# DLRM tower: Gram products quadrant by quadrant, dummies up to the first selection, and the last tile's chain in parts

### What is the reference?

```python
e = jnp.stack([tbl_f[ids[:, f]] for f in range(26)], axis=1)      # 512 x 26 x 128
sd = jnp.einsum('bfd,bd->bf', e, dense)                           # 26 products with the dense vector
ss = jnp.einsum('bfd,bgd->bfg', e, e)
pairs = ss[:, iu, ju]                                             # 325 pairs, f < g
z = jnp.concatenate([dense, sd, pairs], axis=1)
h = jnp.concatenate([z, dense], axis=1)                           # 607 columns
h = jnp.maximum(h @ W_top1 + b_top1, 0.0)                         # 512
h = jnp.maximum(h @ W_top2 + b_top2, 0.0)                         # 256
y = h @ W_top3                                                    # 1
```

### What was edited?

Within half a Gram the loops are exchanged: the samples of one group of 32 columns run in a row, sixteen of them, then those of the next. The opening's 91 short and 3 long dummies become 4 long ones, 4 more behind the first spreading of ids and 1 more behind the first high part. TensorE's order changes after that: quads 5 and 6 come behind the last selection, tile 2 is finished and tile 3's dense part of layer 1 is done before the last quad, and dummies stand in seven places. Of the last tile, the far pairs are picked by VectorE, and the transposes, copies and layer 1 of the pairs come in two parts. The DMA of the ids for the gathers is issued by ScalarE instead of SyncE. The lists of ScalarE and VectorE follow.

```diff
-WARM, PAD = 3, 91
+WARM, PAD, PAD_LAST = 4, 0, 14
...
-            sp.dma_start(ids_sb[:, :, :], ids).then_inc(ids_in, 16)
...
-                for g in range(half * GP // 2, (half + 1) * GP // 2):
-                    for s in range(4):
+                for s in range(4):
+                    for g in range(half * GP // 2, (half + 1) * GP // 2):
                         c = t * P + s * GP + g
                         last = nc.tensor.matmul(
                             ps[s * VP:(s + 1) * VP, GRAM * BANK + g * VP:GRAM * BANK + g * VP + COLS],
...
+            def transpose_last_pairs(part):
+
+                t = LAST
+                if part == 0:
+                    pe.wait_ge(picked_ready, 3 * t + 1)
+                    pe.wait_ge(pairs_kept, t)
+                else:
+                    pe.wait_ge(last_far_ready, 2)
+                for k in range(1) if part == 0 else range(1, KC):
+                    last = nc.tensor.transpose(last_pairs_place(k), picked[:, k * CR:(k + 1) * CR], ident[:, :])
+                last.then_inc(pairs_done, 1)
+
+            def last_layer1_pairs(part):
+                t = LAST
+                pe.wait_ge(pairs_kept, t + 1 + part)
+                for n in range(KH):
+                    for k in range(1) if part == 0 else range(1, KC):
+                        last = nc.tensor.matmul(h1_place(t, n), wp[0:CR, k, n * P:(n + 1) * P], pairs[0:CR, t % 2, k, :],
+                                                start=False, stop=(k == KC - 1 and n > 0))
+                    if part and n:
+                        last.then_inc(h1_done, 1)
...
-            keep_warm(PAD, VP, VP)
-            keep_warm(WARM)
-            for n in range(5):
-                spread_ids(n)
+            keep_warm(PAD, VP, VP, free=GRAM + 1)
+            keep_warm(WARM, free=GRAM + 1)
+            spread_ids(0)
+            keep_warm(4, free=GRAM + 1)
+            spread_ids(1)
+            pe.wait_ge(hi_ready, 1)
+            keep_warm(1, free=GRAM + 1)
             select(0)
-            for n in range(5, 8):
+            for n in range(2, 8):
                 spread_ids(n)
...
             transpose_quad(5)
-            select(8)
             transpose_quad(6)
-            select(9)
+            keep_warm(2, free=GRAM + 1)
+            gram_half(0, 0)
             transpose_quad(7)
-            select(10)
             layer1_dense(0)
             transpose_quad(8)
-            gram_half(0, 0)
             gram_half(0, 1)
-            transpose_quad(9)
+            keep_warm(4)
             gram_half(1, 0)
...
+            transpose_quad(14)
+            layer2(2)
+            layer3(2)
+            layer1_dense(3)
+            keep_warm(PAD_LAST, VP, VP)
+            keep_warm(4)
+            transpose_quad(15)
+            keep_warm(2)
+            gram_half(3, 0)
             gram_half(3, 1)
-            layer2(2)
-            transpose_pairs(3)
-            layer1_dense(3)
-            layer1_pairs(3, 0)
-            layer3(2)
-            layer1_pairs(3, 1)
+            keep_warm(5)
+            transpose_last_pairs(0)
+            transpose_last_pairs(1)
+            last_layer1_pairs(0)
+            last_layer1_pairs(1)
             last_layer2()
             layer3(3)
...
+            def pick_last_far():
+                dve.wait_ge(gram_kept, 2 * BT)
+                dst = picked[:, NEAR * RUN:PAIRS].rearrange("p (b w a) -> p b w a", b=2, w=FAR)
+                for b, first in enumerate(FAR_FIRST):
+                    src = gram[:, LAST % 2, first:first + FAR * (VP + 1)].rearrange("p (w a) -> p w a", w=FAR)[:, :, 0:FAR]
+                    dve.tensor_copy(dst[:, b, :, :], src).then_inc(last_far_ready, 1)
```

More of the change, by code:

```diff
@@ L157, in dlrm_tower @@
         picked_ready = sem("picked_ready")
+        last_far_ready = sem("last_far_ready")
         pairs_done = sem("pairs_done")
@@ L186, in h1_place @@
             if t == LAST and n == KH - 1:
-                return bank(TR + 1)[:, 0:P]
+                return bank(TR)[:, 0:P]
             return bank(H1_BANKS[n // 2])[:, n % 2 * P:(n % 2 + 1) * P]
@@ L192, in h2_place, with last_pairs_place @@
                 return bank(H2_BANK)[:, 0:P]
-            return bank(TR)[:, 0:P] if t >= LAST - 1 else bank(H1_BANKS[1])[:, 2 * P:3 * P]
+            return bank(GRAM + 1)[:, 0:P] if t == LAST else bank(H1_BANKS[1])[:, 2 * P:3 * P]
+        def last_pairs_place(k):
+            return bank(GRAM if k else Z_BANK)[0:CR, k * P:(k + 1) * P]
         HALF = (slice(0, SK // 2), slice(SK // 2, SK))
@@ L269, in select @@
                 if n:
-                    pe.wait_ge(hi_ready, splits(n))
                     pe.wait_ge(lo_ready, splits(n))
@@ L276, in select @@
                 for k in range(SK):
-                    if n == 0 and k % (SK // 2) == 0:
-                        pe.wait_ge(hi_ready, 1 + 2 * k // SK)
-                        pe.wait_ge(lo_ready, 1 + 2 * k // SK)
+                    if k % (SK // 2) == 0 and n == 0:
+                        pe.wait_ge(lo_ready, k // (SK // 2) + 1)
                     if k < VK:
@@ L307, in gram_half @@
                     if t == 0:
-                        pe.wait_ge(twice_kept, 1)
+                        pe.wait_ge(twice_kept, 2)
                         pe.wait_ge(sel_kept, len(SEL_GROUPS))
@@ L338, in layer1_dense @@
                     pe.wait_ge(h1_kept_dve, KH // 2 * t)
-                    if t < LAST:
-                        pe.wait_ge(h2_kept_dve, t)
+                    pe.wait_ge(h2_kept_dve, t)
+                if t == LAST:
+                    pe.wait_ge(quad_kept, len(GROUPS) - 1)
                 for n in range(KH):
@@ L343, in layer1_dense, with keep_warm @@
                                      start=(n % 2 == 0 or t == LAST and n == KH - 1), stop=False)
-            def keep_warm(n, rows=P, cols=B):
+            def keep_warm(n, rows=P, cols=B, free=Z_BANK):
                 for _ in range(n):
-                    nc.tensor.matmul(bank(Z_BANK)[0:rows, 0:cols], zeros[:, 0:rows], zeros[:, 0:cols],
+                    nc.tensor.matmul(bank(free)[0:rows, 0:cols], zeros[:, 0:rows], zeros[:, 0:cols],
                                      start=True, stop=True)
+            def transpose_last_pairs(part):
[17 more added lines that the diff above has]
+                        last.then_inc(h1_done, 1)
             def layer1_pairs(t, half):
@@ L352, in layer1_pairs @@
                 for n in range(half * KH // 2, (half + 1) * KH // 2):
-                    done = n % 2 == 1 or t == LAST and half == 1
                     for k in range(KC):
                         last = nc.tensor.matmul(h1_place(t, n), wp[0:CR, k, n * P:(n + 1) * P], pairs[0:CR, t % 2, k, :],
-                                                start=False, stop=(k == KC - 1 and done))
-                    if done:
+                                                start=False, stop=(k == KC - 1 and n % 2 == 1))
+                    if n % 2:
                         last.then_inc(h1_done, 1)
@@ L364, in layer2 @@
                     pe.wait_ge(y_kept, t)
-                if t == LAST - 1:
-                    pe.wait_ge(quad_kept, len(GROUPS))
                 for m in range(MH):
@@ L409, in _ @@
             select(2)
+            select(3)
             transpose_quad(1)
-            select(3)
+            select(4)
             transpose_quad(2)
-            select(4)
+            select(5)
             transpose_quad(3)
-            select(5)
             select(6)
+            select(7)
             transpose_quad(4)
-            select(7)
+            select(8)
+            select(9)
+            select(10)
             transpose_quad(5)
-            select(8)
             transpose_quad(6)
-            select(9)
+            keep_warm(2, free=GRAM + 1)
+            gram_half(0, 0)
             transpose_quad(7)
-            select(10)
             layer1_dense(0)
             transpose_quad(8)
-            gram_half(0, 0)
             gram_half(0, 1)
-            transpose_quad(9)
+            keep_warm(4)
             gram_half(1, 0)
             transpose_pairs(0)
-            transpose_quad(10)
+            transpose_quad(9)
             layer1_pairs(0, 0)
@@ L436, in _ @@
             layer2(0)
-            transpose_quad(11)
+            transpose_quad(10)
             transpose_pairs(1)
@@ L440, in _ @@
             layer1_dense(1)
+            layer1_pairs(1, 0)
+            transpose_quad(11)
+            layer1_pairs(1, 1)
             gram_half(2, 0)
-            layer1_pairs(1, 0)
-            layer1_pairs(1, 1)
+            layer2(1)
             gram_half(2, 1)
-            layer2(1)
             transpose_quad(12)
+            layer3(1)
+            layer1_dense(2)
             transpose_pairs(2)
             transpose_quad(13)
[L449 to L453, removed]
             layer1_pairs(2, 0)
             layer1_pairs(2, 1)
-            gram_half(3, 1)
-            layer2(2)
-            transpose_pairs(3)
```

(125 more changed lines are left out.)

### What does the profiler show before the change?

One profiled execution on the slowest core, in us unless ns is written; L12 is line 12 of the kernel. 1 busy time (PEld: TensorE's weight loads), 2 busy tenths in 40 slices (PEclk: granted clock), 3 DMA queues, 4 the chain that ended last, 5 costly groups with the idle time before them and its releaser, 6 DMA issues.

```text
span 112.6 us, 3618 instructions
## 1 busy us (share of the span) xinstructions
PE 98.9 (88%) x1584; PEld 81.6 (72%) x1585; DVE 58.3 (52%) x118; ACT 55.1 (49%) x98; POOL 71.8 (64%) x67
## 2 busy tenths in 40 slices
PE   5879999999999997689995774699999998599992
PEld 5548767788888884658784563597889896599890
DVE  4369999779999999697940012004300420025021
ACT  4089966899856984479303204320702084024302
POOL 2778877778789788878887777767776750000000
DMA  1899998545476399821112112221221120000000
GB/s 33 228 261 223 236 234 228 169 115 143 141 221 183 61 276 338 281 53 47 47 32 61 52 51 61 63 52 52 64 57 48 52 61 15 6 0 6 0 0 0
DMA packets 5446, 11.97 MB, mean 106 GB/s; under 512 B 1676, under 2 KB 2192, under 8 KB 5431
## 3 DMA queue, kind: packets, MB, share of 16 engines
q1 hardware_dynamic: 3510, 7.81, 24.7%
q0 software_dynamic: 1920, 3.94, 13.6%
HBM read 11.74 MB, written 0.00 MB: 104 GB/s over the span
## 4 chain that ended last, share of the span: by engine, by line
POOL 61%; issue 17%; PE 13%; DMA 4%; POOLq 1%; ACT 1%
POOL emb L248 61%; PE ps L355 5%; PE ps L315 2%; DMA emb<-in_tbl,ids_sb 2%; PE ps L369 2%; DMA ids_sb<-in_ids 2%; PE ps L383 1%; POOLq L77 1%; PE ps L393 1%; PE ps L342 1%; PE ps L300 0%; ACT vecs L512 0%; ACT h L542 0%; PE ps L326 0%; ACT y_sb L546 0%
## 5 line engine op out<-in xcount | busy, mean ns | idle before, releaser
L248 POOL DMA_INDIRECT emb<-in_tbl,ids_sb x60 | 71.1, 1184 | 19.4 <-issue 18.0
L649 DVE TENSOR_SCALAR onehot<-ids_all,row_no 125x512 fp32r<-125x512 f16 x77 | 33.1, 490 | 5.4 <-ACT ids_all L470 2.9
L288 PE MATMUL ps<-onehot,table_hi 125*128 125x512 f32 x77 | 32.4, 421 | 0.6 <-DVE table_lo L640 0.6
L289 PE MATMUL ps<-onehot,table_lo 125*128 125x512 f32 x77 | 31.4, 408 | 0.0
L288 PEld LDWEIGHTS ps<-onehot,table_hi 125*128 125x128 f32 x77 | 15.5, 201 | 4.7 <-ACT table_hi L480 1.3
L315 PE MATMUL ps<-vecs 128*32 128x28 f32 x1024 | 13.8, 196 | 4.6 <-issue 3.1
L289 PEld LDWEIGHTS ps<-onehot,table_lo 125*128 125x128 f32 x77 | 15.4, 200 | 2.9
L672 DVE TENSOR_SCALAR h<-ps,small_sb 128x128 f32<-128x128 f32 x8 | 2.5, 348 | 27.5 <-PE ps L355 27.5
L512 ACT ACTIVATE vecs<-ps 128x512 f32<-128x512 f32 (+1 forms) x16 | 9.2, 573 | 15.5 <-PE ps L300 15.5
L315 PEld LDWEIGHTS ps<-vecs 128*32 128x32 f32 x1024 | 11.3, 109 | 7.3 <-issue 5.0
L300 PE MATMUL ps<-ident,emb 128*128 128x128 f32 x60 | 9.6, 279 | 3.9 <-DMA emb<-in_tbl,ids_sb 3.8
(11 more groups left out here) (42 smaller groups left out, 75.9 us busy)
## 6 DMA issues: line engine op xcount, KB each, us to landing
part<-in_tbl SPq DMA_DIRECT2D x10, 448.0 KB
emb<-in_tbl,ids_sb POOLq DMA_INDIRECT x60, 3.4
wp<-in_w_pairs SPq DMA_DIRECT2D x1, 768.0 KB, 6.5
part<-in_tbl SPq DMA_DIRECT2D x10, 52.0 KB
part<-in_w_dense SPq DMA_DIRECT2D x1, 512.0 KB, 5.0
w_sb<-in_w SPq DMA_DIRECT2D x1, 512.0 KB, 5.1
part<-in_tbl SPq DMA_DIRECT2D x2, 224.0 KB
x_sb<-in_x SPq DMA_DIRECT2D x1, 256.0 KB, 6.7
```

The source lines that it names most:

```text
L248: pool.indirect_dma_start(out=emb[:, t, i, :], out_offset=None, in_=tables[GAT[i]], in_offset=bass.IndirectOffsetOnAxis(ap=ids_sb[:, t, GA ...
L288: nc.tensor.matmul(out, table_hi[0:SP, n % TB, k, :], hot, start=(k == 0), stop=False)
L289: nc.tensor.matmul(out, table_lo[0:SP, n % TB, k, :], hot, start=False, stop=(k == SK - 1)).then_inc(onehot_used, 1)
L649: dve.tensor_scalar(onehot[0:SP, c % OH, :], ids_all[0:SP, n, :], row_no[0:SP, k:k + 1], None, ALU.is_equal).then_inc(onehot_ready, 1)
```

### How fast was the old version?

| | before |
|---|---|
| median time | 114.43 us |
| time of the profiled execution | 114.43 us |
| its span | 112.6 us |
| busy: PE, PEld, DVE, ACT, POOL | 98.9, 81.6, 58.3, 55.1, 71.8 us |
| chain that ended last, by engine | POOL 61%, issue 17%, PE 13%, DMA 4% |
| Gram matmuls (L315), busy | 13.8 us in 1024 instructions |
| last gather issued; transposes of the last quad begin | 91.07 us; 93.7 us |

### Faster or slower?

Slower: a run takes 13.3% more time than it did.

The changed kernel took 131.71 us (median of 12 executions, 128.16 to 134.67) against 115.27 us for the kernel before on the same chips (113.02 to 117.53). The ratio is 1.133, with a 95% interval of 1.119 to 1.148; it leaves out the executions that a lower granted clock made slower (ten of the twelve of the changed kernel; the other two took 128.16 and 129.57 us), which is why it isn't quite that of the two medians. The kernel is slower by 13%, beyond the range that was forecast.

A forecast was written before the change was run, and what follows sets the result against it. TensorE was taken to bound the kernel; +6.4 (Gram) +3 (moved quads, dummies) -2.5 (opening) -1 (last tile) gave about +6 us, so 120.5 us, range 108.5 to 126.5.

The forecast's parts named there:

- The four groups therefore overlap: Gram before the change: samples alternating between four column groups start 10 ns apart, under the 25 ns of 28 columns alone.
- the Gram's term: Sixteen samples in a row in one column group: about 3.1 us per half Gram against 2.3 with waits; eight halves, +6.4 us.
- weight loads hide but matmuls queue: Opening's small dummies, all in one column group: 29 ns per 32 bf16 columns, taken as matmuls queueing while weight loads hide.
- the rest of the sum: Everything besides the Gram: +3 us, -2.5 us and -1 us.
- new dummies and moved transposes: Quads 5 and 6 behind the selections, fifteen long and fourteen short dummies, partly inside waits: +3 us.
- a faster opening: Dummies up to the first selection bring the faster pace earlier: -2 to -3 us of selections, -2.5 in the sum.
- the last tile's chain in parts: Near pairs transposed and multiplied while far ones are picked, tile 2 finished first: about 1 us saved after the last Gram.
- The other side: One-group Gram costs no more than before, TensorE keeps up with gathers, 6 us leave the tail: 109 us; chance faster 0.29.

### Why the prediction had the direction right and the size wrong

The forecast was 120.5 us, slower by 5%; the time was 131.71 us, slower by 13%.

**The main cause** is the order of the Gram's products. With sixteen in a row in one group of 32 columns, half a Gram takes 3.9 us instead of 1.3 to 2.0. The exchange of the two loops alone, in the kernel before, took the time from 113.56 to 125.95 us, 12.4 us; undoing it alone in the changed kernel brought 121.0 us, 7.4 us above the kernel before beside it instead of 16.4 us. With the samples in the changed order but the results put into the four groups in turn, a half took 1.8 to 1.9 us and the kernel 117.94 us. So products in different column groups overlap, and products in one group follow each other at a pace of their own: start by start the trace has 31 to 32 ns within a group, and less only where the group changes. A quarter of that is 8 ns, an estimate for four groups side by side; the fastest halves of the kernel before ran at 8.6 ns (1.29 us, less the 0.19 us of the last instruction, over 127 steps), the slower ones at up to 14. The Trainium skill, TensorEngine Tiling (Array Packing), Key Properties, has it that different tiles can load weights and multiply in parallel; the 1.8 against 3.9 us bear that out for tiles that differ in their columns only.

**What held.** TensorE was the bound: the loss went through to the time almost whole. "The four groups therefore overlap", read from an instruction every 10 ns, was right, and so was the conclusion that a row in one group gives it up; its premise, that 28 columns by themselves take 25 ns, was not shown by its rows, and the run with 14 columns speaks against it. That the waits for instructions would go was right as well: idle time before Gram matmuls fell from 4.6 to 0.6 us.

**The first step that failed is the size of the Gram's term: +6.4 us forecast, +13 us measured** (31.4 us busy and 0.6 idle against 13.8 and 4.6, which is 13.6 us; 12.4 us by the run of that edit alone). I scaled the 122 ns of a 128-column instruction of layer 1 down to 25 ns for 28 columns, as if its time were all columns, and forecast 3.1 us for half a Gram. It took 3.9 us, which is 30 ns for each instruction, and that didn't follow the moving columns at all: with 14 instead of 28 a half took 3.92 us as before. With 16 stationary columns instead of 32 it took 3.23 us, and single starts then stand 25 to 26 ns apart instead of 31 to 32. So most of it is a cost per instruction within one group, and 5 to 6 ns hang on the second 16 columns of weights.

The evidence that I took for "weight loads hide but matmuls queue", 91 dummies of 32 columns in 2.61 us, was of the slow opening, where matmuls of 512 columns start 0.43 us apart; by its columns alone one of 32 then takes 27 ns (an estimate from that row), and 27 ns is what they took from one start to the next. At the fast clock 512 columns take 0.22 us and 32 would take 14 ns by the same estimate, but the changed kernel's fourteen short dummies took 0.52 us at the granted clock of 1.0. Less the 0.18 us of the last one that is 26 ns from one to the next. So the row of the opening, which can be read as columns, hid a pace per instruction that shows at the fast clock.

The Trainium skill, TensorEngine Tiling (Array Packing), Instruction Overhead, gives each matmul an overhead of about 60 cycles and says that one moving column lasts as long as 60. At 2.4 GHz that would be 25 ns, an estimate by that page; it agrees with the unchanged 3.92 us at 14 moving columns and with the 25 to 26 ns at 16 stationary ones, but not with the 31 to 32 ns at 32, and alternating groups ran at 9 to 14 ns, below it. By the measurements it acts within a group and not on the whole array.

**The second step that failed is the rest of the sum** (new dummies and moved transposes, a faster opening, the last tile's chain in parts)**: -0.5 us forecast (+3 -2.5 -1), some +3 to +7 us measured.** By the medians it is 7.4 us with the Gram alternating (121.0 against 113.56 us), 4.4 us with the results put into the groups in turn (117.94), and 4.0 us as what the exchange alone leaves of the whole (16.4 less 12.4 us); by the shortest executions these are 5.1, 5.8 and 2.9 us. The two profiled spans give 3.8 us (17.4 us less 13.6 for the Gram).

- The opening: the first table's selection did begin earlier and reached the fast pace earlier (9.2 instead of 13.5 us). But in the new order the spreading of ids waits for ScalarE to clear the banks, TensorE rested for 1.26 us before 19.7 us, and in the profiled execution the granted clock went to 0.5 until past 26 us. The next work behind the selections began at 58.2 instead of 58.9 us, although three quads' transposes (5, 6 and 7, 1.5 us) and 2.2 us of waits for gathers had gone from ahead of it: by these rows the opening itself lost some 3 us in this execution (an estimate), where -2.5 us was forecast. It doesn't happen in every execution: with half the moving columns, which leaves the opening as it is, the granted clock stayed at 1.0 and that work began at 54.5 us, 4.4 us earlier than before, 3.7 of them for the quads and waits that had gone; then TensorE waited 1.95 us for the rows of the ninth group of gathers (quad 8). Of the twelve executions of the changed kernel the two with a mean granted clock of 1.0 were the shortest, 128.2 and 129.6 us.
- The last tile: tile 2's layers 2 and 3 and tile 3's dense part stand ahead of the last Gram, from 106.55 to 110.41 us, 3.9 us in all. Before, they ran behind it and filled waits for VectorE's and ScalarE's steps (L369, L393 and L342 in the rows below this list). From the end of the last Gram to the end of the span it was 11.0 us before and is 9.6 us now. So 3.9 us came in ahead of the Gram, where TensorE has no free time, and 1.4 us were saved behind it. The forecast counted the saving (1 us) and took the move to be free.
- The dummies: I had them as a plain cost within +3 us (and as fifteen long ones; behind the selections there are seventeen). Taking all of them behind the selections out brought nothing (132.95 us, ratio 1.146 against 1.133, intervals overlapping). In its profiled execution the stretch from tile 3's dense part to the last Gram was 1.3 us shorter (1.07 against 2.39 us), and the one from the end of that Gram to the end of the span 1.4 us longer (11.0 against 9.6 us), as the last tile's layer 1 then ran at the granted clock of 0.5 and took 4.57 instead of 2.94 us. What they cost ahead of the last Gram they give back behind it.

TensorE in the kernel before, behind its last Gram:

```profile
101.57 2.02 PE L369 MATMUL ps<-h,w_sb 128*128 128x128 f32 x16
103.43 0.49 PE L326 MATMUL ps<-ident,picked 128*125 128x128 f32 x3
103.76 1.06 PE L342 MATMUL ps<-x_sb,wd 128*128 128x128 f32 x8
...
106.08 0.60 PE L393 MATMUL ps<-h,small_sb 128*1 128x128 f32 x4
```

Which share of the +3 to +7 us each of these has wasn't measured one by one; the first two are read from the timelines. The ids' DMA that ScalarE issues wasn't run alone either; the last gather is issued 2.1 us earlier (88.97 instead of 91.07 us), and no wait for gathers is left on TensorE in the changed kernel.

**The other side** of the forecast, 109 us (TensorE keeping up with the gathers and tile 2's work gone from the tail), needed a Gram in one group at its old cost. Nothing came near it; the kernel with the alternating Gram and all the rest of the change took 121.0 us.

### What carries over to other kernels?

Small products whose results go to different groups of 32 columns should alternate between the groups; a row in one group cost two to three times as much here, and a matmul's mean duration doesn't tell it (193 against 196 ns), only the distance from one start to the next, or the group's busy time as a whole. Time per instruction could not be scaled down here from large to small shapes: look for a row of small ones at the same clock and in the same group. And work moved out from between the last chain's steps gains only if the engine had free time where it is put; a wait that it used to fill is otherwise just empty, and the clock can fall in it too.

### What did the hardware show that I had not expected?

- In one column group the starts stood 31 to 32 ns apart at 32 stationary columns, whether 28 or 14 columns moved, and 25 to 26 ns apart at 16 stationary columns; in turn over four groups it was 9 to 14 ns on average.
- The short dummies of one group had about the same pace at either clock: 27 ns from start to start in the opening, where matmuls of 512 columns were at half their later pace, and 26 ns at the granted clock of 1.0.
- Two rests of little over a microsecond among small work (1.26 us before 19.7 us; 1.36 us before 123.5 us without the dummies) came with a granted clock of 0.5. Rests of that length don't always: in the kernel before the granted clock shows no fall at 1.65 and 1.30 us of rest (before 45.9 and 61.3 us), nor does it with half the moving columns at 1.26 and 1.95 us.
